# Routed expert tiles: the order of TensorE's transposes, products and waits within a step

**Trace summary.** The page is one execution under the profiler, slowest core; times in us unless marked ns, Lnnn a source line. Parts: engine busy times, 40 slices in busy tenths (PEclk is TensorE's granted clock), DMA queues, the critical chain, the costliest instruction groups (busy, mean ns, idle before and its releaser), DMA issues. The chain is left out here.

```text
span 1865.6 us, 34560 instructions
## 1 busy us (share of the span) xinstructions
PE 1618.1 (87%) x9650; PEld 1253.5 (67%) x9650; DVE 1373.3 (74%) x3710; ACT 1032.9 (55%) x2457; POOL 672.2 (36%) x842
## 2 busy tenths in 40 slices
PE   6897787679983776999999999997889999988997
PEld 5786676569982554554555555544789999967775
DVE  6778999256667887999888888832666666657777
ACT  2555465246664761466576767664556666643443
POOL 2545588410007633121236767620000000056662
PEclk9898899889995996899999999998999999999998
DMA  9322456654444887242354546414964444355552
GB/s 345 120 69 68 96 134 183 173 162 131 132 123 138 275 298 210 58 110 62 70 125 134 175 135 176 129 40 133 274 186 133 131 132 132 119 158 170 164 167 77
DMA packets 291879, 272.72 MB, mean 146 GB/s; under 512 B 138153, under 2 KB 260714, under 8 KB 289644
## 3 DMA queue, kind: packets, MB, share of 16 engines
q1 hardware_dynamic: 267960, 215.41, 39.9%
q0 software_dynamic: 18432, 50.36, 8.9%
q10 hardware_dynamic: 5332, 4.96, 0.8%
HBM read 136.84 MB, written 133.69 MB: 145 GB/s over the span
## 5 line engine op out<-in xcount | busy, mean ns | idle before, releaser
L1880 ACT ACTIVATE ca_PT<-ca_psS 128x512 f32<-128x512 f32 (+3 forms) x768 | 336.4, 494 | 206.0 <-PE ca_psS L1917 201.0
L1421 POOL DMA_INDIRECT g_y<-ys_scratch,pos x128 | 125.0, 977 | 434.7 <-POOLq L73 363.7
L1796 DVE CUSTOM_DVE_ANT_0 ca_masked_row<-ca_psM,mask_row 128x384 f32<-128x384 f32 (+3 forms) x512 | 224.2, 485 | 44.8 <-PE ca_psM L1900 42.7
L1917 PE MATMUL ca_psS<-ca_QS,ca_KS 128*128 128x512 f32 (+1 forms) x480 | 175.4, 369 | 1.4 <-ACT ca_PT L1880 1.4
L1800 DVE TENSOR_REDUCE ca_part<-ca_psM 128x1 f32<-128x512 f32 x256 | 163.6, 684 | 17.0 <-PE ca_psM L1900 15.6
L1929 PE MATMUL ca_psO<-ca_PT,ca_VA 128*17 128x512 f32 (+3 forms) x1536 | 163.1, 497 | 6.0 <-ACT ca_OT L1872 6.0
L790 PE MATMUL fa_psO<-fa_weighed,ident 128*128 128x256 f32 x512 | 132.0, 416 | 38.1 <-DVE fa_weighed L585 38.1
L1900 PE MATMUL ca_psM<-ca_KS,ca_QS 126*128 126x512 f32 (+2 forms) x480 | 159.5, 380 | 5.5 <-DVE ca_part L1796 4.3
L1917 PEld LDWEIGHTS ca_psS<-ca_QS,ca_KS 128*128 128x128 f32 x480 | 90.8, 190 | 87.4 <-ACT ca_PT L1880 58.5
L790 PEld LDWEIGHTS fa_psO<-fa_weighed,ident 128*128 128x128 f32 x512 | 104.9, 210 | 59.8 <-DVE fa_weighed L585 44.4
L391 POOL DMA_INDIRECT xs_scratch<-x_sb,pos x128 | 124.6, 973 | 55.9 <-ACT ca_PT L1880 34.2
(11 more groups left out here) (271 smaller groups left out, 4656.1 us busy)
## 6 DMA issues: line engine op xcount, KB each, us to landing
xs_scratch<-fa_blank SPq DMA_DIRECT2D x32, 640.0 KB, 4.9
x_sb<-xs_scratch SPq DMA_DIRECT2D x143, 128.0 KB, 2.1
ys_scratch<-x_sb SPq DMA_DIRECT2D x143, 128.0 KB, 1.7
xs_scratch<-fa_blank SPq DMA_DIRECT2D x32, 384.0 KB, 6.7
spare<-qk_scratch SPq DMA_DIRECT2D x24, 512.0 KB, 7.4
ca_QS<-qk_scratch SPq DMA_DIRECT2D x20, 512.0 KB, 6.2
ca_KS<-qk_scratch SPq DMA_DIRECT2D x20, 512.0 KB, 7.8
x_sb<-in_ffn SPq DMA_DIRECT2D x16, 608.0 KB, 4.1
```

The source lines that it names most:

```text
L1421: pool.indirect_dma_start(y[:, t % R, k, :], None, y_dram, bass.IndirectOffsetOnAxis(pos[:, t, k:k + 1], 0)).then_inc(got[t % R], 16)
L1796: ins = dve.tensor_tensor_reduce(masked_row[:, (n * NU + u) % BANKS, h * w:(h + 1) * w], bank[:, h * w:(h + 1) * w], mask_row[:, CHUNK - w ...
L1880: act.activation(PT[:, s % PTS, h, off:CHUNK], psS[(GH * s + h) % BANKS][:, off:CHUNK], ACT.Exp)\
L1917: pe.matmul(psS[tile % BANKS][:, off:CHUNK], KS[slot][:, h, kt * P:(kt + 1) * P], QS[slot][:, h, c * CHUNK + off:(c + 1) * CHUNK], start=T ...
```

**Timings so far.**

- time, median of 3 runs: 1855.2 us (1853.49 to 1864.47)
- profiled execution, its own time: 1867.35 us
- its span in the profile: 1865.6 us
- TensorE products busy: 1618.1 us (87%)
- VectorE busy: 1373.3 us (74%)
- ScalarE busy: 1032.9 us (55%)
- first and last up product, both layers: 403.5 and 1630.4 us from the span's start

**Reference program.**

```python
h = xt @ w1e
a, b = jnp.split(h, 2, axis=-1)          # 176 + 176 columns
y = jax.nn.silu(a) * b @ w2e             # 176 -> 256
acc = acc + ce[:, None] * y              # ce: the expert's weight for each token
```

**Modification.** The order of the stages in a step of TensorE was token transposes, up, gated transposes, down; it becomes token transposes, gated transposes, up, down. The gated transposes and all behind them belong to a tile one step older (lag 3 and 4 in place of 2 and 3). The semaphore waits of all four stages are taken out of the stages and stand together ahead of the first transpose. ScalarE and VectorE follow with the high and low halves of the gated rows ahead of the activation and the gating product. The store's lag grows by one.

```diff
--- before.py
+++ after.py
@@ -884,9 +884,9 @@
 
 
         turns_T, turns_Y = [], []
-        for n in range(NT + LAG + 4):
+        for n in range(NT + LAG + 5):
             turns_T += [("o", t) for t in projected(n)] + [("x", n - LAG)] * (0 <= n - LAG < NT)
-            turns_Y += [("o", t) for t in projected(n - 1)] + [("x", n - LAG - 3)] * (0 <= n - LAG - 3 < NT)
+            turns_Y += [("o", t) for t in projected(n - 1)] + [("x", n - LAG - 4)] * (0 <= n - LAG - 4 < NT)
         place_T, place_Y = ({x: k for k, x in enumerate(turns)} for turns in (turns_T, turns_Y))
         assert all(place[k, t] % 2 == t % 2 for place in (place_T, place_Y) for k, t in place if k == "x")
         (xT_done, xhi_done, xlo_done, up_done, silu_done, h_done, hT_done, hhi_done, hlo_done, down_done, y_out) = (
@@ -931,7 +931,7 @@
                     sp.dma_start(o_st[:, t % OB, :].rearrange("p (g n) -> p g n", g=src.shape[1]), src).then_inc(staged[t % OB], 16)
             if load_first is not None:
                 load_first(sp)
-            in_steps(sp, (LAG - 2, load), (LAG + XR + 1, store), tiles=NT, first=FIRST, beside=beside)
+            in_steps(sp, (LAG - 2, load), (LAG + XR + 2, store), tiles=NT, first=FIRST, beside=beside)
             for i in range(YR):
                 sp.wait_ge(stored[i], 16 * len(range(i, NT, YR)))
 
@@ -949,7 +949,7 @@
             def load_owner(t, i, b):
                 _, values = nc.values_load_multi_w_load_instructions(te[0:1, t:t + 1], (pe.engine,), min_val=0, max_val=E - 1,
                                                                       skip_runtime_bounds_check_because="a count of ends, cut to E - 1 where it is written")
-                owners.clear() if t == 0 else owners.pop(t - 4, None)
+                owners.clear() if t == 0 else owners.pop(t - 5, None)
                 owners[t] = values[0]
 
             def free(turns, at, x_out, o_out):
@@ -975,20 +975,24 @@
                     ins = pe.matmul(psY[at % 2][:, 0:HID], oT[:, t % PAIR, k * P:(k + 1) * P], wo[:, k, :], start=k == 0, stop=k == KT - 1)
                 ins.then_inc(s_done, 1)
 
-            def transpose(t, i, b):
+            def wait_rows(t, i, b):
                 pe.wait_ge(x_in[i % XR], (t - i % XR) * 4 + 16)
                 free(turns_T, place_T["x", t], xlo_done, oT_out)
+
+            def transpose(t, i, b):
                 for k in range(KT):
                     ins = pe.transpose(psT[i % 2][:, k * P:(k + 1) * P], xs[:, i % XR, k * P:(k + 1) * P], ident[:])
                 ins.then_inc(xT_done, 1)
 
-            def up(t, i, b):
-                e = owners[t]
+            def wait_up(t, i, b):
                 pe.wait_ge(xlo_done, t + 1)
                 if t < E:
                     pe.wait_ge(low_done, t + 1)
                 if late(t, 2):
                     pe.wait_ge(h_done, t - 1)
+
+            def up(t, i, b):
+                e = owners[t]
                 n = 0
                 for k in range(KT):
                     for x, w in ((x_hi, w_hi), (x_hi, w_lo), (x_lo, w_hi)):
@@ -998,18 +1002,22 @@
                         n += 1
                 ins.then_inc(up_done, 1)
 
-            def transpose_h(t, i, b):
+            def wait_gated(t, i, b):
                 pe.wait_ge(h_done, t + 1)
                 if late(t, 2):
                     pe.wait_ge(hlo_done, t - 1)
+
+            def transpose_h(t, i, b):
                 for k in range(2):
                     ins = pe.transpose(psH[i % 2][:, k * P:(k + 1) * P], h[:, i % 2, k * P:(k + 1) * P], ident[:])
                 ins.then_inc(hT_done, 1)
 
+            def wait_down(t, i, b):
+                pe.wait_ge(hlo_done, t + 1)
+                free(turns_Y, place_Y["x", t], y_out, s_out)
+
             def down(t, i, b):
                 e = owners[t]
-                pe.wait_ge(hlo_done, t + 1)
-                free(turns_Y, place_Y["x", t], y_out, s_out)
                 body, rest, start = KT * WU, KT * WU + HID, True
                 for x, w, first in ((h_hi[:, i % 2, 0:P], w_hi, body), (h_hi[:, i % 2, 0:P], w_lo, body), (h_lo[:, i % 2, :], w_hi, body),
                                     (h_hi[:, i % 2, P:2 * P], w_hi, rest), (h_hi[:, i % 2, P:2 * P], w_lo, rest)):
@@ -1017,13 +1025,14 @@
                                     start=start, stop=first == rest and w is w_lo)
                     start = False
                 ins.then_inc(down_done, 1)
-            for n in range(NT + LAG + 3):
+            for n in range(NT + LAG + 4):
                 for j in range(PAIR):
                     for t in projected(n)[j:j + 1]:
                         transpose_o(t)
                     for t in projected(n - 1)[j:j + 1]:
                         project(t)
-                for lag, stage in ((LAG, transpose), (LAG + 1, up), (LAG, load_owner), (LAG + 2, transpose_h), (LAG + 3, down)):
+                for lag, stage in ((LAG, wait_rows), (LAG + 3, wait_gated), (LAG + 1, wait_up), (LAG + 4, wait_down), (LAG, transpose), (LAG + 3, transpose_h),
+                                   (LAG + 1, up), (LAG, load_owner), (LAG + 4, down)):
                     if lag <= n < NT + lag:
                         stage(n - lag, (n - lag) % POS_TILES, (n - lag) // POS_TILES)
 
@@ -1070,7 +1079,7 @@
                 for t in projected(n - 2):
                     if s_keep is None:
                         keep(t)
-            in_steps(act, (LAG, x_high), (LAG + 1, activate), (LAG + 2, h_high), (LAG + 3, take), tiles=NT, first=FIRST, beside=beside)
+            in_steps(act, (LAG, x_high), (LAG + 3, h_high), (LAG + 1, activate), (LAG + 4, take), tiles=NT, first=FIRST, beside=beside)
             if s_keep is None:
                 for i in range(SB):
                     act.wait_ge(kept[i], 16 * TILES // SB)
@@ -1118,7 +1127,7 @@
             dve.memset(h[:, :, P:2 * P], 0.0).then_inc(h_blank, 1)
             dve.wait_ge(h_blank, 1)
             dve.wait_ge(bo_in, 16)
-            in_steps(dve, (LAG, x_low), (LAG + 1, gated), (LAG + 2, h_low), tiles=NT, first=FIRST, beside=beside)
+            in_steps(dve, (LAG, x_low), (LAG + 3, h_low), (LAG + 1, gated), tiles=NT, first=FIRST, beside=beside)
 
 
 def gather(pool, y_dram, pos, dst, tile, TOP, got):
```

**After the run.** Change in run time: +1.3%.

The changed kernel took 1883.07 us (median of 4 runs, 1877.42 to 1886.7) against 1855.38 us for the kernel before (4 runs, 1853.49 to 1864.47): a ratio of 1.0134, 95% interval 1.01 to 1.0168. (The ratios here are estimates over the single runs and not the quotients of the two medians.) It is slower, by 19 to 31 us.

A forecast was written before the change was run, and what follows sets the result against it. TensorE was taken to bound the routed stages at 2.00 us per tile; a tighter loop making steps 2.05 us adds 10 us over about 190 steps, the drains about 1 us, giving 1866 us, range 1836 to 1888.

The forecast's parts named there:

- a change within 1%: Whole kernel: measured time within 1% of the kernel before, chance 0.55.
- a loss over 1%: Whole kernel: slower than the kernel before by over 1%, chance 0.30.
- TensorE bounds the routed stages, 15 products in 2.00 us: Routed stages: TensorE busy without a gap at full clock, 151 products in 20 us, a tile's 15 in 2.00 us.
- Putting the transposes next to each other saves close to nothing: TensorE's routed step: transposes take 0.11 us each, no switch cost is seen, so adjacent pairs should save close to nothing.
- The new loop costs time: Routed steps: gated rows' low half must be ready before the next step's first transpose; 1.98 us plus signal and weight load.
- Steps of 2.05 us, about 190 of them, 10 us: Full steps of the two routed stages: about 190, each longer by 0.05 us, estimated at 2.05 us, adding 10 us.
- One more step in each drain, 1 us: Drains of the two routed stages: one more step in each, adding about 1 us.
- The way to not slower, 1838 us: Up projection's long first product: if a real 0.09 us loss and the loop fits, 190 steps save 17 us, 1838 us.
- the part up to the end of VectorE's last subtraction: Loop from token transpose through three subtractions: 0.97, 0.42, 0.30 and 0.29 us, 1.98 us in all.
- the way from the subtraction's end to TensorE: Loop's end: signal and a weight load follow the 1.98 us; ScalarE can give some hundredths back; step estimated 2.05 us.

**Why the prediction was right in its cause and short in its size.**

The prediction said 1866 us, in a range of 1836 to 1888 us, with a change within 1% as the likeliest outcome (0.55) and a loss over 1% at 0.30; measured were 1883 us, a loss of 1.3%. Point by point:

- *TensorE bounds the routed stages, 15 products in 2.00 us.* Right: 899 products in 120 us before the change, at the full granted clock.
- *Putting the transposes next to each other saves close to nothing.* Right. With only the order and the lags changed and every wait at its old place the kernel took 1858.4 us against 1856.2 us (ratio 0.9995, 0.9971 to 1.002). A transpose costs 0.11 us from start to start next to products and next to other transposes.
- *The new loop costs time.* Right, and this is the main cause of the measured outcome. VectorE's last subtraction of the gated rows feeds the down products at the end of the step. With its wait at the top, the next step's first transpose waits for it, and that transpose feeds, through ScalarE and VectorE's queue, the next such subtraction. The ring takes 2.04 to 2.28 us, 2.09 on average in the second layer, and TensorE needs 2.00. Moving this one wait back behind the up products brought the kernel from 1883.1 to 1861.1 us; moving the wait for up back instead left it at 1882.5 us; leaving out one subtraction of 0.29 us, with all waits still at the top, brought it to 1863.2 us.
- *Steps of 2.05 us, about 190 of them, 10 us.* This term was mis-sized; it measured 17 us (6.0 in the first layer, 11.0 in the second). The number of steps was right: of the 212 distances between token transposes 190 are full steps (the others, most of them where weights are split beside the tiles, take 2.6 us and more after the change). 2.05 us is the commonest step, but it was reached by luck, since two links were wrong and cancelled: the part up to the end of VectorE's last subtraction was put at 1.98 us and takes 1.79 in such a step, since ScalarE starts earlier and VectorE's next operation starts 0.34, not 0.42, us behind the last; the way from the subtraction's end to TensorE was left about 0.07 us and takes 0.26. What wasn't foreseen is that the ring varies: in the second layer two steps in eight take 2.12 us, and one takes 2.24 to 2.28, where the loops of ScalarE and VectorE begin a new turn. With these the full steps average 2.08 us in the first layer and 2.09 in the second, against 2.00 before, which is 16 of the 17 us. The kernel before shows the same delays (from ScalarE's copy of the down product to its high half 0.40 us for 0.28, from there to VectorE's low half 0.50 for 0.41), so they could be read ahead of the change; they had slack there and have none in a closed ring.
- *One more step in each drain, 1 us.* Also mis-sized: the stretch from the last token transpose to the last down product grew by 1.5 us in each layer, 3 us together. With the new order and lags but every wait at its old place it was 0.5 to 0.6 us in each, about the 1 us foreseen; the rest goes with the waits at the top.
- *The way to not slower, 1838 us, if the long first product (0.41 us against 0.32) is a real loss.* It isn't: with the four transposes adjacent the down product lost its long record (0.36 to 0.28 us) and the step stayed at 1.99 to 2.00 us. Only distances between starts count.

The two corrected terms, 17 and 3 us, make 20 us. The two timings of the changed kernel gave 27.7 and 21.4 us; their intervals (19 to 31 and 12 to 34 us) hold 20, and with a scatter of some 20 us from run to run the difference isn't resolved.

**What to carry to other kernels.**

Before waits are gathered at the top of a pipelined step, follow each awaited event back: if it depends on work that the same step's top releases, a ring closes, and its length, wake-up included, must stay below the step of the bounding engine. Here an early event (the low half of the token rows) could be awaited at either place for free; only the last one mattered. Read the delays of every engine in the ring over a whole turn of its loop, not in one step: what has slack today may set the step tomorrow. And where records overlap, judge a saturated engine by its instruction count in a window, not by its busy share: 99.7% busy hid a loss of 3.4% here.

**What the runs showed of the hardware.**

- From the end of a VectorE record to the start of the TensorE product that waited for it are 0.25 to 0.26 us, in 187 of 190 full steps of the changed kernel, with only 0.03 us of weight load visible ahead of the product. The Trainium skill, "TensorE: Matmul & The Clock Gate", in the table ahead of its first section, says that the engine's queue pulls weight loads ahead of products in flight. That agrees where nothing is awaited (load 0.11 us ahead of a token transpose in the kernel before, 461.33 against 461.44); in the changed kernel the load stayed behind the gathered waits.
- Where a loop of eight steps on ScalarE and VectorE begins a new turn, ScalarE's first operation starts 0.40 us (first layer) or 0.47 us (second) after the operation before it instead of 0.28, and VectorE's first starts 0.50 us after ScalarE's instead of 0.41. This stands in the profiles of both kernels, at every turn behind the loop's entry and not in the steps written out behind the loop, so the place of the delay is shown; no run changed the loops, so what in the turn costs it is open. In the changed kernel such a step took 2.21 to 2.28 us. The steps of 2.12 us, every fourth in the second layer, come from a copy on ScalarE that starts 0.09 us late; its cause is open.
- The stages ahead of the routed tiles took 384.4 to 400.6 us in the profiles, whatever the kernel. That alone moves a span by more than half of the effect under study, and it is why stages, not spans, had to be compared.
